# Attention on 8 cores: projections in a PSUM bank of their own, softmax denominators on quarters of the array, scaling by GpSimd

**Profiler page.** One profiled execution on the slowest core, in us unless ns is written; L12 is line 12 of the kernel. 1 busy time (PEld: TensorE's weight loads), 2 busy tenths in 40 slices (PEclk: granted clock), 3 DMA queues, 4 the chain that ended last, 5 costly groups with the idle time before them and its releaser, 6 DMA issues.

```text
span 2407.4 us, 38046 instructions; the slowest of 8 cores (2400.1 to 2407.4 us)
## 1 busy us (share of the span) xinstructions
PE 2151.4 (89%) x11934; PEld 844.1 (35%) x12069; DVE 1314.0 (55%) x2168; ACT 1368.8 (57%) x1387; POOL 344.9 (14%) x658
## 2 busy tenths in 40 slices
PE   3778888889799999999899999999988789999996
PEld 1322222222344444444433333333323344444442
DVE  4467767667776228301646665566656577445313
ACT  2157666776467324500569999998984366007402
POOL 2100000000542112000400000000003552122002
PEclk9899999999899999999999999999999899999998
DMA  7230001005066762121112212222150166742236
GB/s 191 36 55 16 16 19 23 18 17 176 2 218 220 243 170 84 62 75 49 18 41 66 65 56 70 66 65 65 58 123 18 40 197 210 236 149 78 76 96 214
DMA packets 140456, 222.62 MB, mean 92 GB/s; under 512 B 32132, under 2 KB 69796, under 8 KB 140264
## 3 DMA queue, kind: packets, MB, share of 16 engines
q1 hardware_dynamic: 103704, 172.47, 23.3%
q0 software_dynamic: 36560, 47.72, 8.3%
HBM read 184.76 MB, written 41.94 MB: 94 GB/s over the span
## 4 chain that ended last, share of the span: by engine, by line
PE 70%; DVE 11%; issue 7%; ACT 7%; POOL 3%; DMA 2%; DVEq 0%; ACTq 0%; POOLq 0%; SPq 0%
PE psA L1114 10%; PE psA L1156 8%; PE psB L1156 8%; PE psB L1661 5%; PE psA L1710 5%; PE psB L1114 4%; PE psB L1722 4%; PE psA L730 4%; PE psB L1726 4%; ACT pbuf L914 3%; PE psB L749 3%; PE psA L327 2%; PE psB L753 2%; PE psA L719 2%; PE psA L683 2%
## 5 line engine op out<-in xcount | busy, mean ns | idle before, releaser
L1924 ACT ACTIVATE pbuf<-psA,negb 128x1024 bf16<-128x1024 f32 x512 | 549.8, 1120 | 43.5 <-PE psA L1710 42.2
L914 ACT ACTIVATE pbuf<-psA,nb 128x1024 bf16<-128x1024 f32 (+1 forms) x320 | 300.9, 984 | 115.2 <-PE psA L730 112.5
L1114 PE MATMUL psA<-xT,wb 128*128 128x512 bf16 x1379 | 312.8, 380 | 12.4 <-ACT hbuf L1412 4.8
L1156 PE MATMUL psA<-wb,hbuf 128*128 128x512 bf16 x876 | 229.6, 379 | 1.9 <-DVE s_ss L1368 0.7
L1156 PE MATMUL psB<-wb,hbuf 128*128 128x512 bf16 x881 | 229.9, 379 | 0.8
L1722 PE MATMUL psB<-pbuf,v_km 128*64 128x512 bf16 x1024 | 201.1, 387 | 9.7 <-DVE acc L1816 5.3
L1710 PE MATMUL psA<-qpair,kpair 64*128 64x512 bf16 x1024 | 200.4, 386 | 7.5 <-ACT pbuf L1924 2.8
L1726 PE MATMUL psB<-pbuf,ones 128*64 128x512 bf16 x1024 | 198.7, 381 | 0.0
L1114 PEld LDWEIGHTS psA<-xT,wb 128*128 128x128 bf16 x1408 | 136.9, 98 | 175.9 <-issue 16.3
L840 DVE TENSOR_SCALAR pbuf<-pbuf 128x1024 bf16<-128x1024 bf16 (+1 forms) x320 | 118.6, 371 | 112.2 <-ACT pbuf L914 112.0
L730 PE MATMUL psA<-qA,kA 96*128 96x512 bf16 (+1 forms) x320 | 117.9, 368 | 44.5 <-DVE kA L822 22.3
(11 more groups left out here) (233 smaller groups left out, 3029.6 us busy)
## 6 DMA issues: line engine op xcount, KB each, us to landing
wb<-wq_scr SPq DMA_DIRECT2D x144, 256.0 KB, 2.6
wq_scr<-wb POOLq DMA_DIRECT2D x128, 256.0 KB, 4.7
wraw<-w1t SPq DMA_DIRECT2D x32, 512.0 KB, 4.6
wraw<-w2t SPq DMA_DIRECT2D x32, 512.0 KB, 5.3
al_wf<-wupt SPq DMA_DIRECT2D x64, 256.0 KB, 2.6
al_wf<-wdnt SPq DMA_DIRECT2D x64, 256.0 KB, 2.6
wraw<-wupt SPq DMA_DIRECT2D x32, 512.0 KB, 5.0
wraw<-wdnt SPq DMA_DIRECT2D x32, 512.0 KB, 5.4
```

Of the source, the lines that this page charges most:

```text
L914: e.activation(k.pbuf[it.e % NP0][:].rearrange("p (h c) -> p h c", c=512)[:, :, it.off:512], slot.rearrange("p (h c) -> p h c", c=512)[:, ...
L1114: mm = e.matmul(ff_pair(k, hc)[:, th * 512:(th + 1) * 512], f.wb[(p * 64 + 2 * hg + c // 4) % NW][:, (c % 4) * 256 + hx * 128:(c % 4) * 25 ...
L1156: return e.matmul(ff_bank(k, tt), f.hbuf[:, hc * 1024 + tt * 128:hc * 1024 + (tt + 1) * 128], w[:, (hc % 2) * 512:(hc % 2 + 1) * 512], sta ...
L1924: e.activation(k.pbuf1[n % NP1][:], k.psA[:, (n % 2) * 1024:(n % 2 + 1) * 1024], AF.Exp, scale=1.0, bias=k.negb[j % 2][:]).then_inc(k.s["a ...
```

**Starting point.**

- median of 3 executions: 2412.96 us (2410.9 to 2524.87)
- the profiled execution, its own time: 2409.04 us
- its span, slowest core: 2407.4 us (cores 2400.1 to 2407.4)
- busy: TensorE, ScalarE, VectorE, GpSimd: 2151.4, 1368.8, 1314.0, 344.9 us
- granted TensorE clock, mean of the cores: 0.964 to 0.968
- 300 to 350 us (first attention): TensorE, VectorE, ScalarE, GpSimd busy: 42.63, 35.88, 34.32, 0.00 us; clock 0.90
- 1400 to 1500 us (second attention): the same: 97.24, 64.59, 93.39, 2.63 us; clock 1.00

**Computes.**

```python
# first attention: latent projections, rotation, 16 heads, causal
c_q, c_kv = x @ W_DQ, x @ W_DKV
Qc, Qr = c_q @ W_UQ, rope(c_q @ W_QR)         # 64 and 32 columns a head
Kc, Kr = c_kv @ W_UK, rope(x @ W_KR)          # Kr shared by all heads
V = c_kv @ W_UV
scores = jnp.clip(jnp.einsum('bhqd,bhkd->bhqk', Q, K), -80.0, 80.0)
scores = jnp.where(causal, scores, -jnp.inf)
weights = jax.nn.softmax(scores / jnp.sqrt(jnp.float32(d_qk)), axis=-1)
attn = jnp.einsum('bhqk,bhkd->bhqd', weights, V) ; out = attn @ W_O
...
# second attention: 16 heads of 64, all keys
scores = jnp.einsum('bhqd,bhkd->bhqk', q, k)
attn = jax.nn.softmax(scores.astype(jnp.float32), axis=-1)
ctx = jnp.einsum('bhqk,bhkd->bhqd', attn, v) ; out = ctx @ out_w.T + out_b
...
x = x + layernorm(block(layernorm(x)))        # four blocks: attention, quantized FFN, attention, ternary FFN
```

**Patch.** In the first attention the projections leave the list of the slots: 512-column units go into a bank of `psB` at fixed steps, and ScalarE (`q`) and VectorE (`k`, and cosine and sine halves of the rotation) empty it. The denominators come from four products of 32 output rows and 256 columns instead of two of 64 and 512, made for two steps at a time, into one bank. VectorE copies the block out and takes two reciprocals of 128 columns; GpSimd issues eight transfers that spread them to all rows, and multiplies. There are 10 buffers `pbuf` instead of 6 and the products lag 4 steps instead of 3. The second attention has the same quarters; there the queue of SyncE spreads the reciprocals, VectorE multiplies, and there are 5 buffers instead of 4.

```diff
-    rows = k.s[("v_nm", "v_at")[b]]
+    rows = k.s[("g_nm", "v_at")[b]]
...
-            e.wait_ge(rows, 32)
+            e.wait_ge(k.s["v_c0"], 32)
+            e.wait_ge(k.s["v_r0"], 64)
...
-NP0 = 6
-LAG0 = 3
-FILL_AT = (2, 7, 12, 17, 22, 27)
+NP0 = 10
+LAG0 = 4
+UNIT_AT = (("q", 0), ("q", 3), ("q", 6), ("q", 9), ("k", 11), ("k", 13), ("k", 19), ("k", 21),
+           ("c", 23), ("s", 25), ("c", 30), ("s", 32))
+def l0_units():
+    units, counts = [], {"a_fl": 0, "v_fl": 0}
+    for j in range(7):
+        seen = {"q": 0, "k": 0, "c": 0, "s": 0}
+        for kind, i in UNIT_AT:
+            x = seen[kind]
+            seen[kind] += 1
+            if kind in "cs" and j > 5:
+                continue
+            u = Kern()
+            u.kind, u.n, u.at = kind, len(units), 40 * j + i
+            u.j, u.g = j + 1, j // 2 + 1
+            u.nq = x if kind in "qk" else (j % 2) * 2 + x
+            sem = "a_fl" if kind == "q" else "v_fl"
+            counts[sem] += 1
+            u.done = (sem, counts[sem])
+            units.append(u)
+    return units
...
+def l0_ones_at(it):
+    kc = it.f["kc"]
+    if kc % 2 == 0 or kc == 1:
+        return []
+    return [it.e - x for x in range(3 if kc == 3 else 1, -1, -1)]
...
+    for g in range(32):
+        e.wait_ge(k.s["v_r0"], 2 * g + 2)
+        if g >= 2:
+            e.wait_ge(k.s["g_nm"], g - 1)
+        for q in range(4):
+            for half in range(2):
+                row = 64 * (q // 2) + 32 * half
+                e.dma_start(out=k.rB0[g % 2][row:row + 32, (q % 2) * 256:(q % 2 + 1) * 256],
+                            in_=k.rdn0[g % 2][32 * q:32 * q + 32, :]).then_inc(k.s["d_rb0"], 16)
+        e.wait_ge(k.s["d_rb0"], 128 * (g + 1))
+        e.wait_ge(k.s["v_c0"], g + 1)
+        e.tensor_tensor(k.attn[:, g * 512:(g + 1) * 512], k.acc0[g % 2][:], k.rB0[g % 2][:], ALU.mult
+                        ).then_inc(k.s["g_nm"], 1)
+
...
+    def unit(u):
+        if u.n:
+            sem, val = k.l0u[u.n - 1].done
+            e.wait_ge(k.s[sem], val)
+        else:
+            e.wait_ge(k.s["v_tp"], NT)
+            e.wait_ge(k.s["v_pre"], 16)
+        for lk in range(2):
+            if u.kind in "qk":
+                w, c = ((k.w_uqb, k.c_qb), (k.w_ukb, k.c_kvb))[u.kind == "k"]
+                a = w[:, lk * D + u.j * 128:lk * D + (u.j + 1) * 128]
+            else:
+                w, c = ((k.w_qrb, k.c_qb), (k.w_qrsb, k.c_qb))[u.kind == "s"]
+                a = w[:, lk * 512 + u.g * 128:lk * 512 + (u.g + 1) * 128]
+            mm = e.matmul(k.psB[:, 1536:2048], a, c[:, lk * S + u.nq * 512:lk * S + (u.nq + 1) * 512],
+                          start=(lk == 0), stop=(lk == 1))
+        mm.then_inc(k.s["t_fl"], 1)
...
-                e.wait_ge(k.s["v_nm"], it.block - 1)
+                e.wait_ge(k.s["v_c0"], it.block - 1)
...
-        pv, sm = k.psB[:, (it.block % 2) * 1024:][:, 0:512], k.psB[:, (it.block % 2) * 1024 + 512:][:, 0:512]
+        pv = k.psB[:, (it.block % 2) * 512:(it.block % 2 + 1) * 512]
         for hh in range(2):
-            e.matmul(pv[hh * 64:(hh + 1) * 64, it.off:512],
-                     k.v0[:, kc * D + j * 128 + hh * 64:kc * D + j * 128 + (hh + 1) * 64],
-                     p[:, hh * 512 + it.off:(hh + 1) * 512], start=it.first, stop=it.last)
-        for hh in range(2):
-            mm = e.matmul(sm[hh * 64:(hh + 1) * 64, it.off:512], k.ones64[:],
+            mm = e.matmul(pv[hh * 64:(hh + 1) * 64, it.off:512],
+                          k.v0[:, kc * D + j * 128 + hh * 64:kc * D + j * 128 + (hh + 1) * 64],
                           p[:, hh * 512 + it.off:(hh + 1) * 512], start=it.first, stop=it.last)
         mm.then_inc(k.s["t_pv"], 1)
+    def denominators(it):
+        if it.first and it.block:
+            e.wait_ge(k.s["v_r0"], 2 * it.block)
+        p = k.pbuf[it.e % NP0]
+        for q in range(4):
+            h, part = q // 2, q % 2
+            lo, end = max(it.off, part * 256), (part + 1) * 256
+            if lo < end:
+                mm = e.matmul(k.psB[32 * q:32 * q + 32, 1024 + lo - part * 256:1280], k.ones64[:, 0:32],
+                              p[:, h * 512 + lo:h * 512 + end], start=it.first,
+                              stop=(it.f["kc"] == 4 * it.f["qb"] + (3 if part else 1)))
+        mm.then_inc(k.s["t_on0"], 1)
+    units = {u.at: u for u in k.l0u}
     for it in items:
         if it.kind != "e":
             project(it)
             continue
         scores(it)
+        if it.e in units:
+            unit(units[it.e])
         if it.e >= LAG0:
             product(steps[it.e - LAG0])
+            for x in l0_ones_at(steps[it.e - LAG0]):
+                denominators(steps[x])
...
+    def unit(u):
+        c, ps = slice(u.nq * 512, (u.nq + 1) * 512), k.psB[:, 1536:2048]
+        if u.kind == "q":
+            return
+        e.wait_ge(k.s["t_fl"], u.n + 1)
+        if u.kind == "k":
+            if u.j >= 2 and u.nq == 0:
+                e.wait_ge(k.s["t_i"], [x for x in steps if x.f["j"] == u.j - 2][-1].n + 1)
+            e.tensor_copy(k.kA[u.j % 2][:, c], ps).then_inc(k.s["v_fl"], 1)
+        elif u.kind == "c":
+            e.wait_ge(k.s["v_qr"], 4 * u.g + u.nq)
+            e.tensor_tensor(k.rt[0][:], ps, k.cos[:, c], ALU.mult).then_inc(k.s["v_fl"], 1)
+        else:
+            if u.g >= 2 and u.nq == 0:
+                e.wait_ge(k.s["d_op"], 48 * 2 * (u.g - 1))
+            e.tensor_tensor(k.rt[1][:], ps, k.sin[:, c], ALU.mult).then_inc(k.s["v_fl"], 1)
+            e.wait_ge(*it_done(u))
+            e.tensor_tensor(k.qr[u.g % 2][:, c], k.rt[0][:], k.rt[1][:], ALU.add).then_inc(k.s["v_qr"], 1)
...
-        pv, sm = k.psB[:, (g % 2) * 1024:][:, 0:512], k.psB[:, (g % 2) * 1024 + 512:][:, 0:512]
-        rd = k.rden0[g % 2]
-        if part < 4:
+        if part == 0:
             e.wait_ge(k.s["t_pv"], it.e + 1)
-            c = slice(part * 128, (part + 1) * 128)
-            e.reciprocal(rd[:, c], sm[:, c]).then_inc(k.s["v_r"], 1)
+            if g >= 2:
+                e.wait_ge(k.s["g_nm"], g - 1)
+            e.tensor_copy(k.acc0[g % 2][:], k.psB[:, (g % 2) * 512:(g % 2 + 1) * 512]).then_inc(k.s["v_c0"], 1)
             return
-        e.wait_ge(k.s["v_r"], 4 * g + 4)
-        c0 = it.f["j"] * S + it.f["qb"] * 512
-        e.tensor_tensor(k.attn[:, c0:c0 + 512], pv, rd[:], ALU.mult).then_inc(k.s["v_nm"], 1)
-
+        e.wait_ge(k.s["t_on0"], it.e + 1)
+        if g >= 2:
+            e.wait_ge(k.s["d_rb0"], 128 * (g - 1))
+        c = (part - 1) * 128
+        e.reciprocal(k.rdn0[g % 2][:, c:c + 128], k.psB[:, 1024 + c:1152 + c]).then_inc(k.s["v_r0"], 1)
+    units = {u.at: u for u in k.l0u}
     for it in items:
         if it.kind != "e":
             fill(it)
             continue
         clamp(it)
-        if todo:
-            norm(*todo.pop(0))
-        if len(todo) > 3:
-            norm(*todo.pop(0))
+        for x in todo:
+            norm(*x)
+        todo = []
         if it.e >= LAG0 and steps[it.e - LAG0].last:
-            todo += [(steps[it.e - LAG0], part) for part in range(5)]
-    todo += [(steps[-1], part) for part in range(5)]
-    for x in todo:
-        norm(*x)
+            done = steps[it.e - LAG0]
+            norm(done, 0)
+            norm(done, 1)
+            todo = [(done, 2)]
+        if it.e + 1 in units:
+            unit(units[it.e + 1])
+    for part in range(3):
+        norm(steps[-1], part)
...
-                e.wait_ge(k.s["t_pv"], it.e - NP0 + 1)
+                e.wait_ge(k.s["t_on0"], it.e - NP0 + 1)
             e.activation(k.pbuf[it.e % NP0][:].rearrange("p (h c) -> p h c", c=512)[:, :, it.off:512],
                          slot.rearrange("p (h c) -> p h c", c=512)[:, :, it.off:512], AF.Exp,
                          scale=EXP_SCALE, bias=k.nb80[:]).then_inc(k.s["a_i"], 1)
+            u = units.get(it.e)
+            if u is not None and u.kind == "q":
+                e.wait_ge(k.s["t_fl"], u.n + 1)
+                if u.j >= 2 and u.nq == 0:
+                    e.wait_ge(k.s["t_i"], [x for x in steps if x.f["j"] == u.j - 2][-1].n + 1)
+                e.activation(k.qA[u.j % 2][:, u.nq * 512:(u.nq + 1) * 512], k.psB[:, 1536:2048],
+                             AF.Identity).then_inc(k.s["a_fl"], 1)
...
-NP1 = 4
+NP1 = 5
...
+def l1_ones_at():
+    at = [[] for _ in range(64 + LAG1 + 1)]
+    for i in range(0, 64, 2):
+        at[i + 3 + (1 if i % 16 == 0 else 0)] += [i, i + 1]
+    return at
+def l1_norms_at():
+    at, todo, pv_at = [], [], l1_pv_at()
+    for n in range(64 * 8 + 16):
+        j, i = divmod(n, 64)
+        ended = []
+        if j and i <= LAG1:
+            ended += [4 * (j - 1) + x // 16 for x in pv_at[64 + i] if x % 16 == 15]
+        if j < 8:
+            ended += [4 * j + x // 16 for x in pv_at[i] if x % 16 == 15]
+        parts = []
+        for g in ended:
+            parts.append((g, 0))
+            todo += [(g, 1), (g, 2)] + [None] * 8 + [(g, 3), (g, 4)]
+        if todo and not ended:
```

(125 more changed lines are left out.)

27 lines of the change are left out of this document (11 added, 16 removed).

**Outcome.** Run time went down by 2.8%.

The changed kernel runs at 0.9722 of the time of the kernel before (95% interval 0.9684 to 0.9761), faster by 2.8%. Its undisturbed executions took 2341.95 and 2348.8 us against 2410.9 and 2412.96 us. The median of its four executions, 2392.64 us, is no measure of the change: in two of them one die ran at a lower clock.

What follows compares the result with a forecast made beforehand. The prediction took ScalarE, held up by shared score slots, to bound the first attention: 320 us of work plus 25 idle, 90 us less. With about 10 us from the second attention, it forecast 2315 us, between 2280 and 2375.

Steps and rivals of the forecast that it cites:

- ScalarE's idle time is the slots: First attention: ScalarE's 115.2 us idle before exponentials come from score slots shared with projections; moving those out removes most gaps.
- the gap of 4.18 us: First attention: one exponential's wait of 4.18 us behind a rotation projection, cited as evidence that the shared slots cause idling.
- ScalarE's floor is 320 us: First attention: ScalarE's own work, about 301 us of exponentials plus 19 us of query copies, comes to about 320 us.
- 25 us idle are left: First attention: short diagonal steps and head changes should leave ScalarE 25 us idle, making the stage 345 us.
- the slot ring: First attention: two score slots shared by exponentials and the next head pair's projections, claimed as the idle time's source.
- GpSimd's chain fits, though VectorE may be stalled: First attention: transfers and multiplication take 10.5 us a block, 336 us for 32, just inside; uneven blocks may stall VectorE.
- Quarters return 10 us in the second attention: Second attention: ScalarE is busy 549.8 us, idle only 43.5; shorter ones products should return about 10 us.
- The way to a slower kernel: First attention: issues and landing take 15 us a block, GpSimd sets 480 us, total near 2455 us; slower had chance 0.05.
- its own terms, 439 and 345: First attention: 301 + 115 + 14 + 9 = 439 us before against 345 us after, stated as 90 us less.

**Why the prediction was right in direction and too high in gain.**

The main cause of the gain: the projections of the next heads left the two score slots. With them put back in the slots and all else kept, the first attention took 432 to 469 us, as long as before (433 to 440) or longer; with them in a bank of their own, 369 to 381 us. Of the 67 us that the slowest core's span lost, 57 are this stage and 17 the second attention; other stages gave 6 back. Carried to full clock by the cores' times at half clock (an estimate), the stage is 414 us before, 410 us with the projections back in the slots and 368 us changed. So by this estimate, of the 57 us about 41 are the projections' place, 5 the rest of the change and 11 a clock that was at half for a shorter time, 34 us instead of 55 on the slowest core; the forecast put the clock at nothing.

The forecast was 98 us less (2315 us); the ratio of 0.9722 on 2412.96 us stands for 2346 us. Point by point:

- **ScalarE's idle time is the slots.** Right in the main, by the run that put the projections back. But TensorE, on which ScalarE waited, also stood 17.5 us for VectorE's scaling of earlier blocks, and the gap of 4.18 us that was put down to a rotation projection begins during such a wait of 2.56 us, with the clock at half for part of what follows.
- **ScalarE's floor is 320 us.** Right for ScalarE's own work: exponentials 296.9 us and query copies 17.0. It wasn't the floor of the stage.
- **25 us idle are left.** Here the forecast failed. The slowest core kept 72.1 us, so the stage took 381 us instead of 345. The step behind it, that the idle time was the slot ring and "not TensorE's work", held only while the ring was the narrower limit. Once it was gone, TensorE's fixed order of scores, units, values' and ones products was the next limit: with the reload of x held back, where the clock stayed at 1.00, the stage took 366 us and TensorE was busy 338 of them, more than ScalarE's 306. With half of each projection and most of every second step's ones products left out as well the stage fell by about 18 us (366 to 349 us) and ScalarE's idle time from 59 to 42 us. Placing the units elsewhere (378 to 394 us) or taking the multiplication off GpSimd (378 to 382 us) bought nothing. Of the last 42 us, waits of TensorE for VectorE are seen in the timeline, but how they split wasn't settled.
- **GpSimd's chain fits, though VectorE may be stalled.** Both right. A block costs about 4.2 us for eight issues of 527 ns, 1.4 for the landing and 1.35 for the product, 7.0 us instead of 10.5. But once, as the last pair begins, the spread meets the reload of x: GpSimd waits 7.3 us, then VectorE 2.5, TensorE 2.8. On seven of eight cores the clock then fell to half for part of the stage's end. With the reload held for 16 steps the stage took 366 us on every core, 7 to 15 us less on seven of them and 2 us on the eighth, whose clock hadn't fallen. About 3.6 of the 9 us that this gave an average core came back as a longer output projection.
- **Quarters return 10 us in the second attention.** Right, and low: 17 us. With every quarter issued twice it took 616 to 620 us instead of 575 to 582. The forecast priced the columns alone; that each change between products of 64 and 32 output rows costs TensorE about 0.1 us, an estimated 25 us here, was not in it.
- **The way to a slower kernel**, 15 us a block on GpSimd, did not happen.

Of the 36 us by which the slowest core's first attention missed 345 us, 15 are the stop by the reload and the half clock behind it, and the other 21 are TensorE's sequence, of which the run with less work took 18 away. In the sum of 98 us, the first attention gave 57 where 90 were put down (its own terms, 439 and 345, make 94), the second 17 instead of 10, and the other stages took 6 where nothing was put down; to within 1 us that is the missing 31.

**What to carry to other kernels.**

When one wait is taken away, price the next limit from rows too: sum an in-order engine's whole sequence for a unit of work (here a pair of heads on TensorE, with the starts of its products and not their columns alone) before its consumer's busy time is called the floor. A new chain through a DMA should be placed against the large transfers that share its time, and given slack where another engine waits for it. Shorter work on TensorE is worth little while another wait paces it: with the projections left in the slots, quarters and all gave the first attention no gain (432 to 469 us against 433 to 440).

**What the runs showed of the hardware.**

A VectorE instruction on bf16 in SBUF stood still while GpSimd multiplied: a 512-column clamp took 1.36 us, ending 0.16 us after GpSimd's multiplication of 1.32 us; with that multiplication on VectorE the clamp's mean went back from 492 to 285 ns. The Trainium skill, page "SBUF — State Buffer", section "SBUF: two separate sides", says that a GpSimd operation and a VectorE operation in a two-port mode or with two SBUF inputs take one pair of ports as an exclusive lock, held for a whole instruction; the trace agrees, with these numbers.

Small transfers of the spread landed after 1.4 us of waiting in a quiet stretch and after 7.3 us while the reload ran and 339 to 363 GB/s moved in all, though they were issued from another queue. The Trainium skill, page "DMA: Bandwidth & Descriptors", section "Issuing engines are not separate DMA queues", says that all DMAs, whichever engine starts them, run on the same 16 DMA engines and interleave; the trace agrees.

After a stop of TensorE, 2.8 us on the slowest core and 1.6 to 3.3 us on the six others, the granted clock fell from 1.00 to 0.50 (of its two levels, from 2.4 to 1.2 GHz), for about 34 us on the slowest core and 17 to 21 us on the others, and a score product took 0.59 to 0.63 us instead of 0.38. Where the reload was held back there was no such stop, and the clock stayed at 1.00 to the stage's end on all eight cores. Each us at half clock made the first attention 0.35 to 0.42 us longer, an estimate from the cores' times in three kernels.

TensorE's products started about 0.1 us later where the number of output rows changed: 0.31 us from a pair of values' products of 64 output rows to ones products of 32, and 0.22 us to ones products of 64.

Exponentials that find their scores ready follow each other faster than their own length: six of 1.11 us ran in 6.14 us, 1.02 us each. So scores that come earlier shorten ScalarE's busy time as well (549.8 to 538.3 us in the second attention, at an unchanged mean of 1.12 us each), not its idle time alone.
